# A third slot row buffer, weights asked for in mid-round, two subtractions and two copies earlier, and unread products on TensorE

**Profiler page.** The page is one execution under the profiler, slowest core; times in us unless marked ns, Lnnn a source line. Parts: engine busy times, 40 slices in busy tenths (PEclk is TensorE's granted clock), DMA queues, the critical chain, the costliest instruction groups (busy, mean ns, idle before and its releaser), DMA issues. The chain is left out here.

```text
span 1828.2 us, 43724 instructions
## 1 busy us (share of the span) xinstructions
PE 1707.2 (93%) x14346; PEld 1496.3 (82%) x14346; DVE 1106.6 (61%) x2457; ACT 1059.6 (58%) x2675; POOL 764.5 (42%) x787
## 2 busy tenths in 40 slices
PE   6999999999999999999999999999996989885897
PEld 5888888888989888888888888988884877774787
DVE  5666666666675666666666666665663777673222
ACT  4656566666666665656666666666562666552221
POOL 3625253443526161625243342525251555553233
PEclk9999999999999999999999999999998999996899
DMA  4313122121213030213122121313022555553592
GB/s 151 81 33 79 31 70 52 49 59 42 69 32 81 26 84 26 78 36 74 45 57 58 43 64 38 70 32 83 23 53 64 143 165 166 170 164 104 189 329 79
DMA packets 110173, 150.54 MB, mean 82 GB/s; under 512 B 27912, under 2 KB 75788, under 8 KB 109648
## 3 DMA queue, kind: packets, MB, share of 16 engines
q1 hardware_dynamic: 103568, 135.97, 26.7%
q0 software_dynamic: 4480, 12.14, 1.7%
q10 hardware_dynamic: 1984, 0.92, 0.2%
HBM read 113.49 MB, written 37.04 MB: 82 GB/s over the span
## 5 line engine op out<-in xcount | busy, mean ns | idle before, releaser
L368 POOL TENSOR_TENSOR cs<-craw,cs 128x512 fp32r<-128x512 f32 x128 | 165.6, 1294 | 670.8 <-ACT cs L451 670.8
L656 PE MATMUL s_bank<-ct,qu 128*128 128x258 f32 x3072 | 430.8, 289 | 1.7 <-ACT prob L462 1.4
L656 PEld LDWEIGHTS s_bank<-ct,qu 128*128 128x128 f32 x3072 | 385.3, 189 | 25.9 <-issue 20.0
L462 ACT ACTIVATE prob<-s_bank,negmax 128x257 f32<-128x257 f32 x512 | 242.9, 477 | 257.8 <-DVE negmax L554 255.1
L656 PE MATMUL u_bank<-pt,cs 128*128 128x512 f32 x1536 | 379.5, 395 | 0.3 <-ACT pt L426 0.3
L656 PEld LDWEIGHTS u_bank<-pt,cs 128*128 128x128 f32 x1536 | 280.1, 188 | 58.9 <-ACT pt L426 0.5
L554 DVE TENSOR_REDUCE negmax<-s_bank 128x1 f32<-128x257 f32 x512 | 210.7, 421 | 190.6 <-PE s_bank L656 190.5
L373 POOL TENSOR_TENSOR prob<-prob,rinv 128x1024 f32<-128x1024 f32 x112 | 212.1, 1894 | 116.3 <-DVE rinv L558 115.9
L531 DVE TENSOR_TENSOR pt<-pt_bank,pt 128x512 fp32r<-128x512 f32 x256 | 173.3, 682 | 3.0 <-ACT pt L426 2.9
L361 POOL TENSOR_TENSOR craw<-craw,clast 128x512 f32<-128x512 f32 x128 | 164.4, 1285 | 0.0
L550 DVE TENSOR_SCALAR u<-u_bank,c_last_group 128x512 f32<-128x512 f32 x128 | 96.0, 750 | 104.2 <-ACT u L445 104.1
(11 more groups left out here) (170 smaller groups left out, 2662.1 us busy)
## 6 DMA issues: line engine op xcount, KB each, us to landing
craw<-in_ctx SPq DMA_DIRECT2D x128, 256.0 KB, 2.6
w_expert<-in_w_ffn SPq DMA_DIRECT2D x32, 768.0 KB, 7.5
clast<-in_ctx SPq DMA_DIRECT2D x128, 128.0 KB, 3.1
buf_d<-empty_rows SPq DMA_DIRECT2D x16, 642.5 KB, 5.8
rows<-buf_d SPq DMA_DIRECT2D x32, 257.0 KB, 3.6
v_d<-v_sb SPq DMA_DIRECT2D x16, 272.0 KB, 2.3
v_bd<-v_d SPq DMA_DIRECT2D x64, 68.0 KB
x_next<-in_x SPq DMA_DIRECT2D x16, 256.0 KB, 2.6
```

The source lines that it names most:

```text
L368: pool.tensor_tensor(cs[:, s, 1, :, :], craw[:, b % CS, :, :], fp(cs[:, s, 0, :, :]), ALU.subtract).then_inc(c_split, 1)
L462: nc.scalar.activation(prob[:, b % 2, r, :], bank_of(("s", b, r))[:, 0:LK], ACT.Exp, bias=negmax[:, b % 2, r:r + 1], accum_out=rowsum[:, b ...
L656: mm = pe.matmul(out, w, m, start=first and i == 0, stop=last and i == len(terms) - 1)
```

**Starting point.**

| what | us |
|---|---|
| time, median of 3 runs (lowest, highest) | 1829.06 (1823.3, 1839.34) |
| the profiled execution, and its span | 1829.99, 1828.2 |
| TensorE busy, over the span | 1707.2 (93%) |
| TensorE busy between 100 and 1310 us (cross-attention) | 1187.43 of 1210 |
| TensorE busy, granted clock, 15 to 20 us | 2.03 of 5, 0.70 |
| TensorE busy, granted clock, 20 to 30 us | 9.80 of 10, 0.81 |
| TensorE busy, granted clock, 1400 to 1410 us (start of the self-attention) | 2.78 of 10, 0.50 |
| TensorE busy, granted clock, 1410 to 1420 us | 8.40 of 10, 0.85 |
| TensorE busy, granted clock, 1450 to 1650 us (rounds of the self-attention) | 176.5 of 200, 0.93 to 1.00 |
| TensorE busy, granted clock, 1650 to 1700 us (its last rounds, and the first products of the experts) | 23.14 of 50, 0.59 |
| last TensorE work before the experts' block, first in it | ends 1682.24, starts 1694.42 |

**Task.**

```python
x = x + xattn(layernorm(x), ctx, ctx)         # 16 heads of 64, softmax over 257 rows
x = x + attn(layernorm(x))                    # 16 heads of 16, alibi bias, softmax over 32 tokens
x = x + ffn(layernorm(x))
# ffn: logits = xt @ w_router; top1 = argmax; gate = probs[top1]
#      pos = place among the tokens of the same expert, in token order; accepted if pos < 160
#      y = (silu(buf @ w_gate) * (buf @ w_up)) @ w_down ; out = xt + y * gate (accepted tokens)
```

**Change tried.**

- `prepare`: the first two context tiles have their last row subtracted here, on GpSimd, and no more at the start of `cross_attention`. TensorE turns the last context rows (`cx`) at the end of the block instead of the start. Products that nobody reads are put at its start and end (`keep_busy`, 2 and 2).
- `cross_attention`: in the batch after `turn_x` the copy and subtraction of `xt` go ahead of the first two exponentials (ScalarE) and maxima (VectorE). In the first batch of a group GpSimd scales before it subtracts. The last group's second output product goes to another bank.
- `self_attention`: three buffers of `token_row` instead of two; the weights of a round are asked for once the turned probabilities of this round are copied, ahead of the spreading of v and of the store of z. Unread products: 4 at the start, 4 in round 16, 1 in round 17, 8 at the end.
- `experts`: 3 unread products at the start.

```diff
+def keep_busy(pe, out, ident, n):
+    for _ in range(n):
+        pe.matmul(out[:, :], ident[:, :], ident[:, :].unsqueeze(1).broadcast_to([P, 4, P]), start=True, stop=True)
...
 # prepare, gpsimd
+            for b in range(2):
+                pool.wait_ge(l_in[b], 16)
+                pool.wait_ge(c_in[b], 16)
+                pool.tensor_tensor(craw[:, b], craw[:, b], clast[:, b, :].unsqueeze(1).broadcast_to([P, KC, D]), ALU.subtract)
...
 # prepare, tensor
             pe.wait_ge(const_in, 16)
-            pe.wait_ge(cx_in, 16)
-            for c in range(KC):
-                mm = pe.transpose(c_ps[:, c * NB:(c + 1) * NB], cx[:, c * P:(c + 1) * P], ident[:, :])
-            mm.then_inc(cx_turned, 1)
+            keep_busy(pe, unread, ident, 2)
             pe.wait_ge(xn_done, 1)
...
+            pe.wait_ge(cx_in, 16)
+            for c in range(KC):
+                mm = pe.transpose(c_ps[:, c * NB:(c + 1) * NB], cx[:, c * P:(c + 1) * P], ident[:, :])
+            mm.then_inc(cx_turned, 1)
+            keep_busy(pe, unread, ident, 2)
...
 # cross_attention, gpsimd
+                    if b == 0:
+                        split_c(g, b)
+                        last_rows(g)
+                        scale(g, b)
+                        subtract(g, b + 2)
+                        continue
...
-            subtract(0, 0)
-            subtract(0, 1)
+            pool.sem_inc(c_less, 2)
...
 # cross_attention, scalar
                 for b in range(1, GB):
-                    exps(g, b, 0)
-                    exps(g, b, 1)
                     if b == LB + 1:
                         for c in range(KC):
                             high(g, xnt[:, 0, c, :], ("xt", c), xt_hi)
+                    exps(g, b, 0)
+                    exps(g, b, 1)
...
 # cross_attention, vector
                 for b in range(1, GB):
-                    maxs(g, b, 0)
-                    maxs(g, b, 1)
                     if b == LB + 1:
                         for c in range(KC):
                             low(xnt[:, 1, c, :], xnt[:, 0, c, :], ("xt", c), xt_hi, g * KC + c + 1)
+                    maxs(g, b, 0)
+                    maxs(g, b, 1)
...
 # cross_attention, tensor: the last group's second product goes to the bank of ("ct", 1)
-                else:
-                    pe.wait_ge(*emptied(g, ("out", 0)))
-                    pe.sem_inc(fills["m"], 1)
-                    pe.sem_inc(empties["m"], 1)
...
-                    out_project(g, 1)
+                    out_project(g, 1, second_out(g, n))
...
 # self_attention
-        HV = HD + 1
+        HV, RB = HD + 1, 3
...
-        row = sb("token_row", [P, 2, KC, RW])
+        row = sb("token_row", [P, RB, KC, RW])
...
 # self_attention, sync
                 if 0 <= r + 1 < G:
                     load_xb(r + 1)
+                if 0 <= r < NW:
+                    sp.wait_ge(pt_ok, (r + 1) * KC)
+                    load_experts(nc.sync, ins, w_expert, we_in, r)
+                if 0 <= r + 1 < G:
                     spread_v(r + 1)
                 if 0 <= r - 1 < G:
                     store_z(r - 1)
-                if 0 <= r < NW:
-                    load_experts(nc.sync, ins, w_expert, we_in, r)
...
 # self_attention, scalar
             def norm_2(i):
                 act.wait_ge(shift2_ok, i + 1)
-                if i >= 2:
-                    act.wait_ge(sent[i % 2], i // 2 * 16 * KC)
-                    act.wait_ge(xt2_full, i - 1)
+                if i >= RB:
+                    act.wait_ge(sent[i % RB], i // RB * 16 * KC)
+                    act.wait_ge(xt2_full, i - RB + 1)
...
 # self_attention, vector, give_slots
-                    dve.wait_ge(sent[s], i // 2 * 16 * KC)
+                    dve.wait_ge(sent[(i - 2) % RB], ((i - 2) // RB + 1) * 16 * KC)
...
 # self_attention, tensor
+            keep_busy(pe, o_b[1], ident, 4)
             for r in range(-2, G + 2):
...
+                if r == G + 1:
+                    keep_busy(pe, q_b, ident, 1)
                 if 0 <= r - 2 < G:
                     count(r - 2)
+                if r == G:
+                    keep_busy(pe, q_b, ident, 4)
...
                 if 0 <= r < G:
                     out_project(r)
+            keep_busy(pe, q_b, ident, 8)
...
 # experts, tensor
+            keep_busy(pe, y_b[1], ident, 3)
             turn(0)
```

More of the change, by code:

```diff
@@ L72, in prepare @@
         cx = sb("c_last", [P, D])
-        turn = [ctx.enter_context(nc.psum_tensor(f"turn{i}", [P, 512], F32)) for i in range(6)]
+        turn = [ctx.enter_context(nc.psum_tensor(f"turn{i}", [P, 512], F32)) for i in range(7)]
+        unread = turn[6]
         wk_ps, x_ps, c_ps = turn[0:NP // PP], turn[4], turn[5]
@@ L116, in _ @@
             nc.scalar.dma_start(cx[:, :], ins["ctx"][:, LM, :]).then_inc(cx_in, 16)
-            act.wait_ge(cx_turned, 1)
-            nc.scalar.activation(cxt[:, :, :].rearrange("p c b -> p (c b)"), c_ps[:, 0:KC * NB], ACT.Copy)
             act.wait_ge(wq_in, 16)
@@ L125, in _ @@
                 nc.scalar.activation(wkt[:, 0, n * PP:(n + 1) * PP, :].rearrange("p a d -> p (a d)"), wk_ps[n][:, :], ACT.Copy).then_inc(wk_hi, 1)
+            act.wait_ge(cx_turned, 1)
+            nc.scalar.activation(cxt[:, :, :].rearrange("p c b -> p (c b)"), c_ps[:, 0:KC * NB], ACT.Copy)
         @block.vector
@@ L306, in turned_before, with second_out, store_x1 @@
             return (g - 1, ("ct", GB + b - CS)) if b < CS else (g, ("ct", b - CS))
+        def second_out(g, n):
+            return (g, ("out", 1)) if n is not None else (g + 1, ("ct", 1))
         @block.sync
         def _(sp):
-            def store_x1(g):
-                sp.wait_ge(*emptied(g, ("out", 1)))
+            def store_x1(g, n=True):
+                sp.wait_ge(*emptied(*second_out(g, n)))
                 sp.sem_inc(passed_sp, 1)
@@ L349, in _ @@
             group(G - 1, last=True)
-            store_x1(G - 1)
+            store_x1(G - 1, None)
             sp.wait_ge(x_out, G * 16)
@@ L400, in group @@
                     split_c(g, b)
-                    if b == 0:
-                        last_rows(g)
                     if b < GB - 1:
@@ L567, in e_low, with add_out @@
                 low(heads[:, 1, p, :], heads[:, 0, p, :], ("e", p), e_hi, g * NP + p + 1)
-            def add_out(g, t):
+            def add_out(g, t, at):
                 if t == 0:
                     dve.wait_ge(x_in, (g + 1) * 16)
-                dve.wait_ge(*filled(g, ("out", t)))
-                dve.tensor_tensor(xg[:, t, :], bank_of(("out", t))[:, 0:D], xg[:, t, :], ALU.add).then_inc(empties["m"], 1)
+                dve.wait_ge(*filled(*at))
+                dve.tensor_tensor(xg[:, t, :], bank_of(at[1])[:, 0:D], xg[:, t, :], ALU.add).then_inc(empties["m"], 1)
             def stats_next(g):
@@ L628, in between @@
                 if g is not None:
-                    add_out(g, 0)
+                    add_out(g, 0, (g, ("out", 0)))
                 if n is not None:
@@ L637, in between @@
                 if g is not None:
-                    add_out(g, 1)
+                    add_out(g, 1, second_out(g, n))
             between(None, 0)
@@ L740, in head_values, with out_project @@
                 mm.then_inc(fills["pt"], 1)
-            def out_project(g, t):
+            def out_project(g, t, to):
                 pe.wait_ge(*emptied(g, ("e", NP - 2)))
                 pe.wait_ge(*emptied(g, ("e", NP - 1)))
-                pe.wait_ge(*bank_free(g, ("out", t)))
-                product(bank_of(("out", t))[:, 0:D],
+                pe.wait_ge(*bank_free(*to))
+                product(bank_of(to[1])[:, 0:D],
                         [(heads[:, i, p, t * P:(t + 1) * P], wo[:, j, p * D:(p + 1) * D])
@@ L794, in between @@
                         pe.sem_inc(empties["m"], 1 + NP)
-                    out_project(g, 0)
+                    out_project(g, 0, (g, ("out", 0)))
                 else:
@@ L923, in self_attention @@
         v_in = [sem(f"v_in{s}") for s in range(2)]
-        z_out = [sem(f"z_out{s}") for s in range(2)]
+        z_out = [sem(f"z_out{s}") for s in range(RB)]
         aggr_ok, var_ok, rstd_ok, shift_ok, xn_ok = (sem(f"ln1_{n}") for n in ("aggr", "var", "rstd", "shift", "xn"))
@@ L938, in self_attention @@
             sem(n) for n in ("n_full", "place_ok", "taken_ok", "own_place", "late", "slot_ok"))
-        sent = [sem(f"sent{s}") for s in range(2)]
+        sent = [sem(f"sent{s}") for s in range(RB)]
         block = ctx.enter_context(nc.Block())
@@ L977, in store_z @@
                 sp.wait_ge(z_ok, i * 2 + 2)
-                sp.dma_start(out_rows[i], row[:, i % 2, :, D:2 * D]).then_inc(z_out[i % 2], 16)
+                sp.dma_start(out_rows[i], row[:, i % RB, :, D:2 * D]).then_inc(z_out[i % RB], 16)
             load_x1(0)
@@ L993, in _ @@
                     store_z(r - 1)
-                if 0 <= r < NW:
-                    load_experts(nc.sync, ins, w_expert, we_in, r)
-            for s in range(2):
```

(29 more changed lines are left out.)

**Forecast.** TensorE was taken to set the pace of cross-attention and self-attention. Terms of 13 + 27 + 6 + 2 + 3 = 51 us off 1829 gave 1779 us, expected between 1764 and 1798 us.

**Outcome.** New time over old: 0.9603, so faster.

The kernel after takes 1757.15 us (median of 4 runs, 1754.38 to 1759.36) against 1827.86 us (median of 4) for the kernel before on the same chip: ratio 0.9603, 95% interval 0.9557 to 0.9650.

A forecast was written before the change was run, and what follows sets the result against it.

The forecast's parts named there:

- the sum: Whole kernel: 13 + 27 + 6 + 2 + 3 = 51 us off 1829, so 1779 us.
- 6 + 2 for the unread products: Clock held at full rate: about 6 us in the last rounds and the experts' first products, 2 at the self-attention's start.
- 3 for the program's start: Program start: two subtractions less in front of the first transpose and a better clock give 3 us.
- the range: Whole kernel: a time between 1764 and 1798 us, with 1779 us expected.
- The term of 13 us: Cross-attention: copying the turned tokens first takes away 13 us of TensorE's 15.7 us wait for a bank.
- The term of 27 us: Self-attention rounds: third buffer and scatter ahead of weights remove the 33.0 us wait for the second norm; 27 us counted.
- the wait that was counted: Cross-attention: TensorE waits 1 us in each group because the next context's bank still holds the turned tokens, 15.7 us altogether.
- little more: Self-attention: TensorE sets the pace and idles little more in a round than its 23 of 1210 us between 100 and 1310.
- the 6 us: Last self-attention rounds and experts' first products: unread products hold the clock at full rate, for about 6 us.
- The way to end slower: Self-attention: weights ahead of v's store delay v; mixing waits over 5 us each round, clock falls, about 1840 us.

**Why the direction was right and the time wrong.**

**The main cause.** The change takes away waits of TensorE, which sets the pace of the two attention stages. Between the profiled spans lie 73.3 us. The largest share, 36.7 us, comes from the self-attention's rounds. There ScalarE's second norm waited for the scatter of the rows of two tiles back, because both shared one of two buffers, and the scatter's packets ran beside 768 KB of expert weights. The third buffer alone, put into the kernel before, gives 32 us (1795.24 against 1827.16), and the weights' move alone 27 us (1800.26). Either cures most of one and the same wait, which falls from 33.0 to 1.7 us; 2.5 us of that are not removed but covered by unread products, without which 4.2 us remain. The next share, 29.4 us, is gained up to the end of the cross-attention.

**Where the sum failed.** The sum was 13 us for the cross-attention, 27 for the rounds, 6 + 2 for the unread products and 3 for the program's start. The waits that it named did go. Two terms were too small, and together they put the time outside the range. The term of 13 us is the larger miss: the cross-attention gave 27.8 us (from the first to the last sum into `xg`, VectorE's addition of an output product, 1274.08 us before and 1246.25 after), 18.1 of them by the term's own reordering and 8.5 by GpSimd's new order, which the sum held at nothing. The term of 27 us counted idle time alone and left out 7 to 9 us of busy time at the lower clock.

**Cross-attention: 13 us forecast, 27.8 had.** Three things were short.
- Copying the turned tokens first was put at 13 us, by the 15.7 us of waits with something given back. Alone, in the kernel before, it gave 16.4 us (1811.72 against 1828.11), and in the trace 1.2 us in each group against 0.98 us of wait (15.7 over 16). Nothing was given back. Where the 0.2 us beyond the wait come from, no run shows.
- GpSimd's new order in a group's first batch was not priced at all. In the kernel before, VectorE's four scalings in the eighth batch met GpSimd's subtraction and took 2.23 us instead of 1.14 us, and TensorE waited 0.6 us for them, 9.5 us in 15 groups. With the old order put back into the kernel after, the wait is there again (9.6 us, 15 times), the cross-attention takes 8.5 us more in the trace, and the time is 1768.8 us, 11.7 us more. One of the four scalings takes 1462 ns there against a median of 342 ns. The Trainium skill ("SBUF — State Buffer", section "SBUF: two separate sides") says that VectorE in a two-port mode and GpSimd share a port pair as an exclusive lock, held for a whole instruction, while the other engine blocks. The trace agrees: one scaling in four is held up by 1120 ns beside a subtraction of 1290 ns. All 64 together take 16.4 us more, 1.09 in each of 15 groups, so the others keep their time. Which mode the scaling runs in no run here shows.
- The last group's second output product no longer waits for the first bank: from one sum into `xg` to the next it was 4.02 us before and is 2.80 after. That 1.2 us was not in the sum.

The page of before had a warning. TensorE idled for 23 of the 1210 us, that is 1.6 us in each group of 85.4 us, and the wait that was counted explains 1.0 of them.

**Rounds: waits right, clock left out.** The prediction took 27 us for the rounds, from a wait of 33.0 us, and expected the clock to matter only at the self-attention's start, in its last rounds and at the experts' start. TensorE's idle time between the first and last residual sum did fall by 27.65 us. The rounds idled far more than the "little more" of the prediction's first sentence: 23.5 of 200 us, against 23 of 1210 in the cross-attention. But TensorE's busy time for the same 2867 instructions fell by 9.05 us as well, since the granted clock rose from 0.95 to 1.00 (full rate is 2.4 GHz). Of these, 5.7 us lie in the rounds up to the last mixing. There the waits of about 2 us had left some stretches of the kernel before at 0.89, and the page of before showed it: 0.93 to 1.00 in these rounds. The other 3.3 us lie in the last pass, which ran at the lower level behind a wait of 7.2 us; they belong to the "last rounds" of the 6 us. About 2 of the 9 us are the luck of the profiled execution: with the four unread products of the program's start left out, the same rounds took 202.8 instead of 200.6 us, and their busy time was 198.85 us.

**Unread products: about as forecast.** I counted 6 + 2 us for the last rounds, the experts' first products and the start of the self-attention. Without any of them the kernel takes 1765.42 us, 8.3 us more than with them. In the traces 2.3 us of that lie at the self-attention's start, 2.3 at its end and 2.1 in the experts' first products; the rest is not tied to them. The products fit into their waits, as argued: the eight at the end take 7.11 us and end 2.4 us before the experts' rows can be asked for. Against the kernel before, the stretch from the last residual sum to the end gave 4.3 us.

**Program start: the gain was short-lived.** I forecast 3 us. The first products of q with the key weights came 1.55 us earlier (22.77 against 24.32). By 66 us the kernel after was 0.4 us behind, as the clock had fallen to 0.83 between 30 and 40 us, where it stood at 1.00 before. Whether it falls there is chance: two kernels with the same program up to that point had 0.83 and 1.00. Leaving out the four unread products of the first block made no measurable difference (1759.62 against 1757.15 us).

**The way to end slower did not occur.** I named the weights ahead of v's store, with the mixing waiting for v. The listed waits of the kernel after hold none for v in memory, although the store's landing rose from 2.4 to 3.6 us (1500 to 1600 us before, 1480 to 1580 us after).

**What to carry to other kernels.**

Where TensorE sets the pace, price a removed wait by the idle time and by the busy time that follows it at the lower clock: here 27.7 us of idle time brought 7 to 9 us more. Compare the idle time of a stage with the waits that you mean to remove: what is left over is a wait that you have not named. Read every reordering in a diff for what it stops from running side by side, also on an engine off the critical path. When two changes attack one wait, as a third buffer and a later transfer did here, don't add their gains: either takes most of it (34.4 and 31.2 us in the rounds, at most 36.7 with both).

**What was unexpected in the hardware.**

- A VectorE scaling of 128x256 takes 342 ns alone and up to 1462 ns beside a 128x512 GpSimd subtraction of 1290 ns. That cost TensorE 0.6 us in 15 of 16 groups.
- A GpSimd scatter of one tile's rows lands 7.2 us after issue beside 768 KB of weights, and 4.3 us when the weights are asked for at another place in the round. The weights themselves landed in 4.2 us instead of 7.3 when only their place was changed.
- The same instructions at the program's start got a clock of 1.00 in one execution and of 0.83 in another.
